# Fourth edge pass: stored-row sums one turn later, around the scans, with the short chains woven between the sums

### What does this kernel compute?

```python
h_src = h[src]
scores = h_src @ a_s + h[tgt] @ a_t
mx = jnp.maximum(jax.ops.segment_max(scores, tgt, num_segments=N), -1000000000.0)
ex = jnp.exp(scores - mx[tgt])
se = jax.ops.segment_sum(ex, tgt, num_segments=N)
attn_weights = ex / (se[tgt] + 1e-10)
agg = jax.ops.segment_sum(h_src * attn_weights[:, None], tgt, num_segments=N)
h_combined = h + agg
h_poincare = _expmap0(h_combined)          # tanh(|u|) * u / |u|
norms = jnp.linalg.norm(h_poincare, axis=1, keepdims=True)
out = jnp.where(norms > MAX_NORM, h_poincare * (MAX_NORM / (norms + 1e-08)), h_poincare)
x = x + out
```

### What was edited?

The stored-row sums move one turn later (group y = n - 4) and stand around the two scans. The generators `lengths`, `shares` and `scales` hold the short operations, and `take` places one of them behind a sum or a scan. The hc sums come last in a turn. xe gets two buffers; SyncE loads xe for c = n - 3 and stores group j = n - 5.

```diff
@@ -2242,14 +2242,14 @@
             ph.step("scaled", "hc", "sq", "unc", "tanh", "tiles_turned", "tile_sums", "sums_turned", "tile_carry", "carry_turned",
                     "filled", "filled_turned")
             d = ph.done
-            xe, he = ph.sb("xe", [P, GS, D]), ph.sb("he", [P, GS, D])
+            xe, he = ph.sb("xe", [P, 2, GS, D]), ph.sb("he", [P, GS, D])
             hc = ph.sb("hc", [P, 2, GS, D])
             sq = ph.sb("sq", [P, GS, D])
             den, n2, th = ph.sb("den", [P, GS]), ph.sb("n2", [P, 2, GS]), ph.sb("th", [P, GS])
             var, ra, rt = ph.sb("var", [P, GS]), ph.sb("ra", [P, GS]), ph.sb("rt", [P, GS])
             unc = ph.sb("unc", [P, GS])
             ga, gb, gc = ph.sb("ga", [P, GS]), ph.sb("gb", [P, GS]), ph.sb("gc", [P, GS])
-            he_in, xe_in = ph.sem("he_in"), ph.sem("xe_in")
+            he_in, xe_in = ph.sem("he_in"), ph.slots("xe_in", 2)
             TB = T // 2
             assert T % 2 == 0 and TB <= P
             keep = ph.sb("keep", [TB, 2, P])
@@ -2328,7 +2328,7 @@
                 @block.sync
                 def _(sp):
                     def group(n):
-                        x, c, j = n - 1, n - 2, n - 4
+                        x, c, j = n - 1, n - 3, n - 5
                         if n == 0:
                             sp.dma_start(keep[:, :, :], PEN[1:EP + 1].rearrange("(k i p) -> i k p", k=2, p=P))\
                                 .then_inc(keep_in, 16)
@@ -2341,11 +2341,11 @@
                             hold(sp, d["hc"], x, None)
                             sp.dma_start(he[:, :, :], edge_rows(HL, x, GS)[:, :, 0:D]).then_inc(he_in, 16)
                         if within(c):
-                            hold(sp, d["put"], c, None)
-                            sp.dma_start(xe[:, :, :], edge_rows(XE2, c, GS)).then_inc(xe_in, 16)
+                            hold(sp, d["put"], c - 1, None)
+                            sp.dma_start(xe[:, c % 2, :, :], edge_rows(XE2, c, GS)).then_inc(xe_in[c % 2], 16)
                         if within(j):
                             ph.store(sp, j, X3, ph.put[:, j % 2, :, :], d["put"], j + 1, ph.put_out)
-                    every(4, group)
+                    every(5, group)
                     ph.end_stores(sp)
 
                 @block.vector
@@ -2355,60 +2355,119 @@
                     ph.start_dve(dve, link)
                     fill_scores(dve, link)
 
+                    def lengths(c):
+
+                        if not within(c):
+                            return
+                        hold(dve, d["sq"], c + 1, None)
+                        hold(dve, d["unc"], c, None)
+                        k = link.go(V.tensor_scalar(var[:, :], n2[:, c % 2, :], 1e-30, None, ALU.max))
+                        yield
+                        link.need(k)
+                        yield from rsqrt(nc, link, rt[:, :], var[:, :], ra[:, :], h=gb[:, :])
+                        hold(dve, d["tanh"], c, None)
+                        V.tensor_tensor(unc[:, :], var[:, :], rt[:, :], ALU.mult).then_inc(d["unc"], 1)
+
+                    def shares(x):
+
+                        if not within(x):
+                            return
+                        hold(dve, d["rows"], (x + 1) * GS, None)
+                        k = link.go(V.tensor_scalar(den[:, :], ph.rows[:, x % 2, :, 258], 1e-10, None, ALU.add))
+                        yield
+                        link.need(k)
+                        k = link.go(V.reciprocal(den[:, :], den[:, :]))
+                        yield
+                        link.need(k)
+
+                    def scales(c):
+
+                        if not within(c):
+                            return
+                        hold(dve, d["unc"], c + 1, None)
+                        hold(dve, d["tanh"], c + 1, None)
+                        yield from expmap_scale(nc, link, ga[:, :], th[:, :], unc[:, :], gb[:, :], gc[:, :])
+
                     def group(n):
-                        a, b, x, c = n, n - 1, n - 2, n - 3
+                        a, b, x, c, y = n, n - 1, n - 2, n - 3, n - 4
+                        longs, parts, ends = lengths(c), shares(x), scales(c)
+
+                        def moved(rows):
+                            for t in rows:
+                                if within(y):
+                                    last = V.scalar_tensor_tensor(ph.put[:, y % 2, t, :], hc[:, y % 2, t, :],
+                                                                  ga[:, t:t + 1], xe[:, y % 2, t, :], ALU.mult, ALU.add)
+                                    if t == GS - 1:
+                                        last.then_inc(d["put"], 1)
+                                take(longs, 1)
+
                         if within(a):
                             s = a % SLOTS
                             ph.gathered(dve, a)
                             hold(dve, d["diff"], a, None)
-                            link(V.tensor_tensor(ph.lg[:, :, 0, 0], ph.got[:, s, :, D],
-                                                 aim_score[:, a * GS:(a + 1) * GS], ALU.add))
-                            hold(dve, d["turned"], a, None)
-                            V.tensor_scalar(ph.top[:, :, 0], ph.lg[:, :, 0, 0], -1e9, None, ALU.max)\
-                                .then_inc(d["top"], 1)
+                            scored = link.go(V.tensor_tensor(ph.lg[:, :, 0, 0], ph.got[:, s, :, D],
+                                                             aim_score[:, a * GS:(a + 1) * GS], ALU.add))
                         if within(b):
                             hold(dve, d["wt"], b + 1, None)
                             hold(dve, d["rows"], b * GS, None)
                             hold(dve, d["acc"], (b - 1) * GS + 1, None)
                             V.tensor_scalar(ph.crow[:, :], ph.rows[:, 1 - b % 2, GS - 1, :], ph.ratio(b), None,
                                             ALU.mult).then_inc(d["crow"], 1)
+                        if within(a):
+                            link.need(scored)
+                            hold(dve, d["turned"], a, None)
+                            V.tensor_scalar(ph.top[:, :, 0], ph.lg[:, :, 0, 0], -1e9, None, ALU.max)\
+                                .then_inc(d["top"], 1)
+                        take(longs, 1)
+                        if within(b):
                             ph.controlled(dve, b)
                             hold(dve, d["acc"], (b - 1) * GS, None)
                             ph.select(dve, b).then_inc(d["msg"], 1)
+                        take(longs, 1)
+                        if within(y):
+                            ph.free_put(dve, y)
+                            hold(dve, xe_in[y % 2], 16 * (y // 2 + 1), None)
+                        moved(range(3))
                         if within(a):
-                            ph.segment_most(dve, link, a)
-                        if within(c):
-                            hold(dve, d["sq"], c + 1, None)
-                            link(V.tensor_scalar(var[:, :], n2[:, c % 2, :], 1e-30, None, ALU.max))
-                            take(rsqrt(nc, link, rt[:, :], var[:, :], ra[:, :], h=gb[:, :]))
-                            V.tensor_tensor(unc[:, :], var[:, :], rt[:, :], ALU.mult).then_inc(d["unc"], 1)
+                            s = a % 2
+                            hold(dve, ph.pen_in[s], 16 * (a // 2 + 1), None)
+                            hold(dve, d["turned"], a + 1, None)
+                            hold(dve, d["most"], a, None)
+                            hold(dve, d["back"], a, None)
+                            found = link.go(V.tensor_tensor_scan(ph.fwd[:, :], ph.pen[:, s, 0:SE], ph.turned[0:1, 0:SE],
+                                                                 ph.bwd[:, 1 - s, SE - 1:SE], ALU.add, ALU.max))
+                        take(longs, 1)
+                        if within(a):
+                            link.need(found)
+                            V.tensor_tensor_scan(ph.bwd[:, s, ::-1], ph.pen[:, s, 1:SE + 1][:, ::-1], ph.fwd[:, ::-1], -BIG,
+                                                 ALU.add, ALU.max).then_inc(d["most"], 1)
+                        take(longs, 1)
+                        moved(range(3, 5))
+                        take(parts, 1)
+                        moved(range(5, 6))
+                        take(parts, 1)
+                        moved(range(6, GS))
+                        take(longs)
+                        take(parts)
+                        if within(a):
+                            ph.differences(dve, a)
                         if within(x):
                             hold(dve, d["crow"], x + 1 if x == NS - 1 else x + 2, None)
-                            hold(dve, d["rows"], (x + 1) * GS, None)
                             hold(dve, he_in, 16 * (x + 1), None)
                             hold(dve, d["sq"], x - 1, None)
-                            rows = ph.rows[:, x % 2, :, :]
```

(28 more changed lines are left out.)

### Where does the old version spend its time?

The page is one execution under the profiler, slowest core; times in us unless marked ns, Lnnn a source line. Parts: engine busy times, 40 slices in busy tenths (PEclk is TensorE's granted clock), DMA queues, the critical chain, the costliest instruction groups (busy, mean ns, idle before and its releaser), DMA issues. The chain is left out here.

```text
span 5757.7 us, 76194 instructions
## 1 busy us (share of the span) xinstructions
PE 4579.6 (80%) x21160; PEld 3383.2 (59%) x21160; DVE 4269.9 (74%) x12711; ACT 2953.7 (51%) x7524; POOL 3452.5 (60%) x3009
## 2 busy tenths in 40 slices
PE   3899999999858888567777588888857647778887
PEld 2777787777736666346555355555534426655554
DVE  4788888888868888379886277777768868865554
ACT  2789999989814444234444255655535533321111
POOL 3566665556276767288882677777444524447776
PEclk9999999999979999778888799999978879999998
DMA  3678888888734444257776255555447765543443
GB/s 122 238 279 287 296 297 296 289 289 295 270 104 127 128 130 125 71 175 256 252 248 208 87 146 156 150 153 148 145 142 252 257 197 152 163 146 126 146 149 121
DMA packets 651611, 1096.76 MB, mean 190 GB/s; under 512 B 88390, under 2 KB 471814, under 8 KB 651069
## 3 DMA queue, kind: packets, MB, share of 16 engines
q1 hardware_dynamic: 525754, 837.10, 42.5%
q0 software_dynamic: 125440, 254.79, 15.6%
HBM read 523.88 MB, written 575.95 MB: 191 GB/s over the span
## 5 line engine op out<-in xcount | busy, mean ns | idle before, releaser
L832 PE MATMUL mm<-w,tt 128*128 128x264 f32 x3136 | 740.8, 390 | 12.8 <-ACT tt L876 7.6
L832 PEld LDWEIGHTS mm<-w,tt 128*128 128x128 f32 x3136 | 587.1, 192 | 106.7 <-ACT tt L876 7.8
L1379 POOL DMA_INDIRECT aim<-F,index x392 | 550.3, 1404 | 119.5 <-issue 119.5
L1379 POOL DMA_INDIRECT got<-F,index x392 | 489.5, 1249 | 209.4 <-issue 109.8
L1538 ACT ACTIVATE rows<-acc 128x260 f32<-128x260 f32 (+1 forms) x588 | 227.1, 386 | 617.1 <-PE acc L1529 558.7
L798 POOL DMA_INDIRECT place<-PLACE,place_ix x392 | 426.6, 1088 | 121.4 <-issue 119.2
L1525 PE MATMUL acc<-got,sel 128*128 128x260 f32 (+1 forms) x1176 | 424.4, 448 | 82.3 <-DVE sel L1500 51.4
L770 POOL DMA_INDIRECT xd<-in_x_dram,index x196 | 215.4, 1099 | 418.7 <-DMA XD<-xd 387.1
L2545 DVE SCALAR_TENSOR_TENSOR agg<-mask,agg,acc 128x128 f32<-128x128 f32 x784 | 248.4, 344 | 265.8 <-issue 110.9
L832 PE MATMUL mm<-wl,tt 128*128 128x264 f32 x1568 | 416.4, 387 | 4.4 <-ACT tt L876 3.4
L1269 PE MATMUL kv<-wkv,ht 128*128 128x512 f32 x784 | 388.6, 620 | 11.2 <-issue 5.7
(11 more groups left out here) (362 smaller groups left out, 13474.5 us busy)
## 6 DMA issues: line engine op xcount, KB each, us to landing
F<-f1o SPq DMA_DIRECT2D x97, 528.0 KB
F<-f2o SPq DMA_DIRECT2D x97, 528.0 KB
HL<-ho SPq DMA_DIRECT2D x97, 528.0 KB
xin<-in_x_dram SPq DMA_DIRECT2D x97, 512.0 KB
H<-h SPq DMA_DIRECT2D x97, 512.0 KB
X<-x3o SPq DMA_DIRECT2D x97, 512.0 KB
out_dram<-oo SPq DMA_DIRECT2D x97, 512.0 KB
drow<-DSTF SPq DMA_DIRECT2D x84, 448.0 KB
```

The source lines that it names most:

```text
L832: last = nc.tensor.matmul(mm[PAIR[stage, q]][:, r, 0:F2W], lhs[:, q, 2 * r + k, :], w[:, k, :], start=(k == 0), stop=(k == KB - 1))
L1379: nc.gpsimd.indirect_dma_start(out=buf[:, n % SLOTS, t, :], out_offset=None, in_=table, in_offset=bass.IndirectOffsetOnAxis(ap=index[:, n ...
```

### How long did it take before?

| what | value |
|---|---|
| time before, median of 3 runs | 5770.52 us (5744.87 to 5775.04) |
| profiled execution, its own time / its span | 5759.53 us / 5757.7 us |
| VectorE busy, share of the span | 4269.9 us, 74% |
| VectorE busy from 4275 to 4693 us (inside the pass) | 356.60 of 418.00 us |
| TensorE / ScalarE / GpSimd busy there | 292.77 / 221.81 / 184.97 us |
| DMA share and rate there | 0.75, 245 GB/s |
| granted TensorE clock there | 0.81 |
| hc sums (L2394) and stored-row sums (L2408) | 196 each, 479 ns median |
| he, xe, and the store of put, each group | 896.0 KB each |

### What did the forecast say?

VectorE and a loop through TensorE bound the fourth edge pass; late transfers lengthen a turn by 6.5 us to about 22.7, 170 us over about 26 turns, plus some 10 for depth: 5,945 us, between 5,865 and 6,015.

### Did it help?

Run time went up by 2.7%.

The changed kernel takes 5,912.98 us (median of 9 runs, 5,892.4 to 5,927.42) against 5,756.62 us for the kernel before (10 runs): a ratio of 1.0267, 95% interval 1.0246 to 1.0288, so 156 us more.

A forecast was written before the change was run, and what follows sets the result against it.

The forecast's parts named there:

- a loop through TensorE: Fourth edge pass: said to set the pace together with VectorE, one turn lasting 16.14 us.
- The landing time: Store queued behind he and xe: releases its sums about 11.4 us from the end of hc.
- The work behind the store: Rest of a turn on VectorE, from stored-row sums through hc with scales: 11.3 us.
- the deeper pipeline: Fourth edge pass: the turn that the pass gains in depth adds some 10 us.
- The wait for the squares: On VectorE, now ahead of the selection: claimed to hide in the stall for the transfers.
- The other side: Transfers land before their sums ask: about 5,728 us; faster by over 0.5% was given chance 0.07.
- the saved chains and waits: VectorE's chained short operations and two idle waits per turn: 1.5 us saved in each of 28 turns.

The follow-up runs named there:

- both edits: Changed kernel with the load of xe and the store issued ahead of he, and the selection ahead of the root chain's first operation: 5,810.15 us, ratio 0.9991.

### Why was the prediction right, and where it was not?

**The main cause.** In the changed kernel the stored-row sums wait for transfers that are issued too late: the load of xe and the store of put stand in SyncE's queue behind the load of he, which waits for the end of the hc sums, and these now come last in a turn. The sums need both transfers about 4 us after he is issued, and the third of the three was done only after 11 to 12 us. VectorE waits 172.5 us in 24 turns for the store and 8.7 us in two more for the load. With those two transfers issued ahead of he and nothing else touched, the excess over the kernel before fell from 2.67% (1.0246 to 1.0288) to 0.94%, and no stored-row sum waited for a transfer. That is about 1.7 of the 2.7 points. The rest is the wait for ScalarE's squares of hc, which stands on VectorE ahead of the selection that TensorE needs for its rows: with the selection moved ahead of that wait as well, the ratio was 0.9991 (0.9967 to 1.0016).

**Direction and bounding.** The direction was right, and so was the cause: the stored-row sums wait for transfers queued behind he. What bounds the pass was right in half. The prediction named VectorE's work and a loop through TensorE together; the runs bear out the loop, as VectorE had less to do with both edits and the time stayed that of the kernel before. The loop runs from the scores through TensorE's transposes, rows and turned-back maxima to VectorE's differences and back to the scores. In the kernel before, TensorE in one turn:

```profile
4483.42 1.65 PE L1438 MATMUL turned<-ident,top 128*1 128x128 f32 x7 [4.65 <-issue]
...
4494.55 0.36 PE L1465 MATMUL back<-less,bwd 1*128 1x1 f32 x2
```

From the first transpose to the last turned-back maximum it took 11.49 us, and with the 4.65 us until the scores that is the turn of 16.14. With the transfers alone moved ahead of he the same stretch took 13.89 us, and with both edits 11.53 us.

**The landing time.** The prediction put the store's landing at 11.4 us from the end of the hc sums, from 7.8 us behind one load and 3 us more for a second; these make 10.8, and it did not say what the other 0.6 us were. Measured from the issue of he, which follows the last hc sum at once, two turns gave 12.05 us (4488.11 to 4500.16) and 11.29 us (4511.11 to 4522.40). With the store moved ahead of he, the sums were released by the second transfer after 8.35 us, so a third of 896 KB adds about 3 to 3.7 us (the second was a load there, the third a store here). The work behind the store, put at 11.3 us, took 10.95 us (4500.16 to 4511.11). The Trainium skill, page "DMA: Bandwidth & Descriptors", section "Queues, rings and completion order", says that descriptors are consumed in ring order on each DMA engine; a cost that grows with the place in the queue agrees with that.

**The turn and the sum.** The prediction gave 22.7 us to about 26 turns alike, 6.5 more than before, and some 10 us for the deeper pipeline: 180 us. On 5,770.52 us that makes 5,950 us; it stated 5,945. Measured were 156 us and 5,912.98 us. Both terms were too large. The turns gave 152.8 us and not 170 (the hc sums spread over 590.8 us, and 438.0 before). The issues of he lie 21.65 to 23.00 us apart in 22 turns only, 22.46 on average, close to 22.7; the three turns ahead of them took 19.1 to 19.8 us, as the first of them has no stored-row sum and the next two wait only for the load. And a turn before was 16.47 us on average over 24 turns, longer than the one of 16.14 that the 6.5 us were counted from. The deeper pipeline cost nothing in the end: the first hc sum came some 5 us later into the pass, but from the last one to the first load of the next stage it took 18.7 us in place of 25.1. Another 14 us of the miss is the start: the kernel before came out at 5,756.62 us over 10 runs, 5,770.52 us over the first three.

**The wait for the squares.** The prediction said that this wait, now ahead of the selection, hides in the stall for the transfers. That was right: taking the selection ahead of it, with the transfers left as they are, gave 1.0264 against 1.0267. It is hidden only while the stall lasts. Once the transfers were out of the way, the same edit brought the ratio from 1.0094 to 0.9991. In one turn of each, TensorE's first row then came 1.45 us behind its first transpose in place of 3.36 us, and its stretch was 2.36 us shorter. Some 0.45 us of that lies in the rows themselves, in a stretch (4400 to 4650 us) with a mean granted clock of 0.81 in place of 0.73.

**The other side.** Here the prediction failed. It said that if the transfers land in time, the saved chains and waits give 1.5 us in each of 28 turns, and some 5,728 us. With the transfers out of the way the kernel was still 0.94% slower, and with the squares out of the way too it was as fast as before, no faster. The prediction counted VectorE's work and left out the loop through TensorE that it had named itself. From the turned-back maxima to the next scores VectorE used to do the scales and seven stored-row sums; now it does seven hc sums with the scales between them, which is nearly as long: TensorE waited for the scores 4.66 us on average in 24 turns before, and 4.55 us in 24 turns with both edits. The saved work is there: from 4400 to 4650 us VectorE was busy 215.03 us before, and 195.72 us in the kernel with both edits, at nearly the same pace. It turned into waits off the loop (from 4330 to 4740 us): 50.9 us before the differences, where the trace names no releaser but TensorE's maxima end just ahead, and 29.6 us for the squares.

### What carries over to other kernels?

When work moves to another place in a turn, read what its transfers stand behind in the issuing engine's order: a second buffer gives no lead if the issue is queued behind a wait for the last work of the turn. A wait that is removed pays only if it lies on the loop that sets the turn; here shorter chains on VectorE moved its idle time and nothing else. Waits can hide behind one another, so the value of removing one is measured with the larger one out of the way.

### What did the runs show of the hardware?

- SyncE's issues themselves get slow behind a burst. In the changed kernel the fourth issue, a load of 3.5 KB behind he, xe and the store of 896 KB each, takes 2.39 us in one turn (4489.74) and 2.66 us in the next. Behind he and xe alone, with the store issued ahead of them, it takes 0.42 us, as it does behind he alone. What holds it up is not shown.
- A short operation on 128x7 values that waits for the one before it began 0.20 us after it (kernel before, 4489.58 and 4489.78). Two that do not need one another begin 0.07 us apart (changed kernel, 4483.54 and 4483.61). Woven between two long sums, one adds about as little: the sums then begin 0.47 us apart (4500.16 and 4500.63), and seven in a row take 2.86 us, 0.40 us apart. The Trainium skill, page "VectorE: DVE Perf Modes", section "The DRAIN you can't avoid", says that the next operation does not start until the pipeline is empty, and adds that one which is not held back starts earlier; the 0.07 us agree with what it adds.
- TensorE's granted clock was lower where TensorE did less: from 4400 to 4650 us it was 0.81 of full speed on average before (busy 175.92 us) and in the kernel with both edits (177.95 us), and 0.70 in the changed kernel (141.56 us). In one turn of the changed kernel TensorE stood idle 4.95 us before the scores and 3.45 us before the turned-back maxima.
